# Wide attention: scores made by query and by key, in place of turned probabilities

**Trace summary.** The page is one execution under the profiler, slowest core; times in us unless marked ns, Lnnn a source line. Parts: engine busy times, 40 slices in busy tenths (PEclk is TensorE's granted clock), DMA queues, the critical chain, the costliest instruction groups (busy, mean ns, idle before and its releaser), DMA issues. The chain is left out here.

```text
span 6739.4 us, 95670 instructions
## 1 busy us (share of the span) xinstructions
PE 5110.8 (76%) x28928; PEld 2906.5 (43%) x28940; DVE 3429.7 (51%) x8135; ACT 2340.6 (35%) x4823; POOL 1431.8 (21%) x1606
## 2 busy tenths in 40 slices
PE   5888888837649994589999999985599947886241
PEld 3555454426513332355655656553233323444131
DVE  3877878830147675633333333334476745555501
ACT  2222222113226562344444444431265623443010
POOL 1666666712311110000000000000111101110043
PEclk7999999968869997799999999997699978998566
DMA  3333333215422220000000000000122212221034
GB/s 123 86 88 84 85 89 85 73 42 172 157 56 70 61 57 13 0 25 0 0 0 0 0 0 0 0 0 5 47 70 61 59 27 61 64 63 28 0 111 101
DMA packets 267535, 347.82 MB, mean 52 GB/s; under 512 B 109048, under 2 KB 192122, under 8 KB 262204
## 3 DMA queue, kind: packets, MB, share of 16 engines
q1 hardware_dynamic: 226620, 250.92, 13.9%
q0 software_dynamic: 40704, 94.24, 5.1%
HBM read 252.99 MB, written 90.70 MB: 51 GB/s over the span
## 5 line engine op out<-in xcount | busy, mean ns | idle before, releaser
L2375 DVE TENSOR_REDUCE neg_max<-ps_scores 128x1 f32<-128x512 f32 (+3 forms) x1536 | 917.7, 622 | 577.1 <-PE ps_scores L2021 316.7
L2245 ACT ACTIVATE exps<-ps_scores_T 128x512 f32<-128x512 f32 (+3 forms) x1536 | 798.4, 543 | 869.4 <-PE ps_scores_T L2036 507.8
L1236 POOL DMA_INDIRECT gathered<-kv_table,row_index x768 | 793.0, 1033 | 506.3 <-DVE sampled L1649 235.9
L446 DVE TENSOR_REDUCE neg_max<-ps_scores 128x1 f32<-128x512 f32 x512 | 352.0, 688 | 875.9 <-PE ps_scores L370 875.9
L2021 PE MATMUL ps_scores<-k_stack,q_stack 96*128 96x512 bf16 (+4 forms) x1536 | 571.7, 373 | 116.2 <-DVE neg_max L2375 88.7
L1429 PE MATMUL ps_picked<-ctx_T,kv_parts 128*64 128x512 bf16 x5376 | 613.8, 383 | 8.4 <-DVE ctx_T L1626 5.5
L2036 PE MATMUL ps_scores_T<-q_stack,k_stack 98*128 98x512 bf16 (+4 forms) x1536 | 555.9, 363 | 54.0 <-DMA q_stack<-max_parts 26.4
L379 PEld LDWEIGHTS ps_turned<-diagonal,probs 128*128 128x128 f32 x4096 | 487.6, 192 | 235.8 <-issue 189.0
L379 PE MATMUL ps_turned<-diagonal,probs 128*128 128x128 f32 x4096 | 560.0, 285 | 17.4 <-DVE diagonal L455 2.6
L418 ACT ACTIVATE probs<-ps_scores,neg_max 128x512 f32<-128x512 f32 x512 | 351.4, 686 | 457.0 <-DVE neg_max L446 457.0
L1626 DVE TENSOR_SCALAR ctx_T<-index_all,key_numbers 128x1024 bf16<-128x1024 f16 x896 | 383.4, 490 | 197.1 <-PE ps_picked L1429 146.1
(11 more groups left out here) (429 smaller groups left out, 7840.4 us busy)
## 6 DMA issues: line engine op xcount, KB each, us to landing
index_all<-index_rows SPq DMA_DIRECT2D x224, 256.0 KB, 3.3
q_parts_dram<-q_parts SPq DMA_DIRECT2D x144, 128.0 KB
k_parts_dram<-k_parts SPq DMA_DIRECT2D x144, 128.0 KB
q_stack<-q_parts_dram SPq DMA_DIRECT2D x96, 192.0 KB
k_stack<-k_parts_dram SPq DMA_DIRECT2D x96, 192.0 KB
kv_table<-kv_rows SPq DMA_DIRECT2D x128, 128.0 KB
gathered<-kv_table,row_index POOLq DMA_INDIRECT x768, 2.6
q_stack<-q_parts_dram SPq DMA_DIRECT2D x96, 128.0 KB
```

Source lines behind the costliest of these rows:

```text
L446: nc.vector.tensor_reduce(neg_max[:, s % 4:s % 4 + 1], ps_s[s % 2][:], AX_X, ALU.max, negate=True).then_inc(maxed, 1)
L1236: nc.gpsimd.indirect_dma_start(got[x][:, t, n - pen[hp], h, :], None, table[u][hp // 2], bass.IndirectOffsetOnAxis(ap=row_idx[u][:, t, hp, ...
L2245: nc.scalar.activation(exps[i % 2][:, h, q0:], ps_t[u % 2][:, q0:], ACT.Exp).then_inc(exp_done, 1)
L2375: nc.vector.tensor_reduce(neg_max[ahead[1] % 2][:, u:u + 1], ps_s[u % 2][:, :keys(t)], AX_X, ALU.max, negate=True).then_inc(maxed, 1)
```

**Starting point.**

| what | value |
|---|---|
| time, median of 3 runs | 6733.19 us (6714.18 to 6734.24) |
| profiled execution: its own time, its span | 6741.12 us, 6739.4 us |
| first to last exponential of this stage | 2893.7 to 4502.4 us |
| 3300 to 3700 us, busy: TensorE | 380.45 of 400 us |
| VectorE | 140.29 us |
| ScalarE | 185.36 us |
| GpSimd | 13.88 us |
| granted TensorE clock there | 1.00 |

**Reference program.**

```python
def _L2_xattn_ref(input_Q, input_K, input_V, W_Q, W_K, W_V, W_O):
    ...
    Q = split_heads(input_Q @ W_Q)
    K = split_heads(input_K @ W_K)
    V = split_heads(input_V @ W_V)
    scores = jnp.einsum('bhsd,bhtd->bhst', Q, K) / np.sqrt(D_K)
    attn = jax.nn.softmax(scores, axis=-1)
    value = jnp.einsum('bhst,bhtd->bhsd', attn, V)
    value = value.transpose(0, 2, 1, 3).reshape(b, s, HEADS * D_K)
    return value @ W_O
...
x = x + _L2_xattn_ref(_layernorm(x, axis=-1), ctx_1024, ctx_1024, L2_xattn_W_Q, L2_xattn_W_K, L2_xattn_W_V, L2_xattn_W_O)
```

**Modification.** Each group's scores are made twice. Once by query (128 queries by 512 keys, both heads into two banks), for the maxima only; once by key (128 keys by 512 queries, both heads into two other banks). The negated maxima of a group, 8 columns, are turned by TensorE into rows, split into two bf16 parts, and spread over all partitions by matmuls with a matrix of chosen rows. VectorE adds the spread maxima to the scores by key, ScalarE takes the exponential in place, and TensorE multiplies by v at once. GpSimd adds the four tiles of exponentials; a matmul with ones gives the sums, VectorE inverts them (128 x 512) and GpSimd multiplies the heads' outputs. The output projection is added up group by group in two PSUM banks. The diagonal matrices, the turning of probabilities and the copies of them are gone. Maxima are made two groups ahead, projections three; one bank is shared by six uses per group (turn, two spreads, q, k, v).

```diff
-    U = HG * QT
+    MAX_ROWS = SLOT + 2 * QT
+    AHEAD = 3
+    USES = ("turn", "spread0", "spread1", "q", "k", "v")
+    BEFORE = 2 * AHEAD + 4
...
+        q, k = [sb(f"q{u}", [P, S]) for u in range(4)], [sb(f"k{u}", [P, S]) for u in range(4)]
         v = [sb(f"v{u}", [P, QT, P]) for u in range(2)]
+        exps = [sb(f"exps{i}", [P, HG, S]) for i in range(QT)]
+        max_spread = [sb(f"max_spread{u}", [P, HG, S]) for u in range(2)]
+        total = sb("total", [P, HG, S])
+        recip = sb("recip", [P, S])
+        headsT = [sb(f"heads_T{u}", [P, S]) for u in range(2)]
+        neg_max = [sb(f"neg_max{u}", [P, P]) for u in range(2)]
+        max_parts = sb("max_parts", [MAX_ROWS, P], BF16)
+        chosen = sb("chosen", [MAX_ROWS, 2 * QT, P], BF16)
+        none16 = sb("none16", [MAX_ROWS, P], BF16)
+        ps_s, ps_t, ps_a = psum("ps_scores", 2), psum("ps_scores_T", 2), psum("ps_added", 2)
+        ps_o, ps_m = psum("ps_out", 1), psum("ps_mixed", 1)
...
+                def add_keys(n):
+                    m = no(n)
+                    if not is_first(n):
+                        pool.wait_ge(summed, m)
+                    for i in range(1, QT):
+                        pool.wait_ge(exp_done, m * QT + i + 1)
+                        first = exps[0] if i == 1 else total
+                        nc.gpsimd.tensor_tensor(total[:], first[:], exps[i][:], ALU.add).then_inc(totalled, 1)
+                        pool.drain()
+                def normalise(n):
+                    pool.wait_ge(inverted, no(n) + 1)
+                    to = headsT[n[1] % 2]
+                    nc.gpsimd.tensor_tensor(to[:], to[:], recip[:], ALU.mult).then_inc(normalised, 1)
+                stage_kv(0)
...
+                def project(n, m):
+                    b, g = n
+                    of = C.nT if m == "q" else C.ctxT
+                    for i in range(DK):
+                        ins = nc.tensor.matmul(ps_m[:], W[m][:, i, g * P:(g + 1) * P], of[:, i, batch_cols(b)],
+                                               start=(i == 0), stop=(i == DK - 1))
+                    ins.then_inc(filled, 1)
...
+                def scores(n, t):
+                    m, u = no(n), n[1] % 4
+                    if t == 0:
+                        pe.wait_ge(qk_ready, 2 * m + 2)
+                    if t or not is_first(n):
+                        pe.wait_ge(maxed, m * QT + t)
+                    for h in range(HG):
+                        own = slice(h * HD, (h + 1) * HD)
+                        ins = nc.tensor.matmul(ps_s[:, h * S:(h + 1) * S], q[u][own, t * P:(t + 1) * P], k[u][own, :],
+                                               start=True, stop=True)
+                    ins.then_inc(scored, 1)
+                def turn_max(n):
+                    pe.wait_ge(maxed, (no(n) + 1) * QT)
+                    nc.tensor.transpose(ps_m[:, :P], neg_max[n[1] % 2][:], C.ident[:]).then_inc(filled, 1)
+                def spread_max(n, h):
+                    pe.wait_ge(max_split, no(n) + 1)
+                    for t in range(QT):
+                        ins = nc.tensor.matmul(ps_m[:, t * P:(t + 1) * P], chosen[:, t * HG + h, :], max_parts[:],
+                                               start=True, stop=True)
+                    ins.then_inc(filled, 1)
+                def scores_T(n, i):
+                    m, u = no(n), n[1] % 4
+                    if i or not is_first(n):
+                        pe.wait_ge(shifted, m * QT + i)
+                    for h in range(HG):
+                        own = slice(h * HD, (h + 1) * HD)
+                        ins = nc.tensor.matmul(ps_t[:, h * S:(h + 1) * S], k[u][own, i * P:(i + 1) * P], q[u][own, :],
+                                               start=True, stop=True)
+                    ins.then_inc(scored_T, 1)
+                def attend(n, i):
+                    m = no(n)
+                    pe.wait_ge(exp_done, m * QT + i + 1)
+                    if i == 0:
+                        pe.wait_ge(v_ready, m + 1)
+                        if not is_first(n):
+                            pe.wait_ge(inverted, m)
+                    for h in range(HG):
+                        own = slice(h * HD, (h + 1) * HD)
+                        ins = nc.tensor.matmul(ps_o[own, :], v[n[1] % 2][:, i, own], exps[i][:, h, :], start=(i == 0),
+                                               stop=(i == QT - 1))
+                    ins.then_inc(valued, 1)
+                def sums(n):
+                    m = no(n)
+                    pe.wait_ge(raw_copied, m + 1)
+                    pe.wait_ge(totalled, (m + 1) * (QT - 1))
+                    for h in range(HG):
+                        ins = nc.tensor.matmul(ps_o[h * HD:(h + 1) * HD, :], C.ones[:, :HD], total[:, h, :], start=True,
+                                               stop=True)
                     ins.then_inc(summed, 1)
+                def output(n, half):
+                    b, g = n
+                    if half == 0:
+                        pe.wait_ge(normalised, no(n) + 1)
+                        if g == 0:
+                            if not (isinstance(b, int) and b == 0):
+                                pe.wait_ge(out_taken, b * 2)
+                            for x in range(2):
+                                nc.tensor.matmul(ps_a[:, x * 512:(x + 1) * 512], none16[:],
+                                                 chosen[:, :QT, :].rearrange("r t c -> r (t c)"), start=True, stop=True)
+                    for t in (2 * half, 2 * half + 1):
+                        ins = nc.tensor.matmul(ps_a[:, t * D:(t + 1) * D], headsT[g % 2][:, t * P:(t + 1) * P], wo[:, g, :],
+                                               start=False, stop=True, skip_group_check=True)
+                    ins.then_inc(out_added, 1)
+                def mixed(n, use):
+                    pe.wait_ge(taken, uses(n, use))
...
+                def pair(n):
+                    last, before, following, far = on(n, -1), on(n, -2), on(n, 1), on(n, AHEAD)
+                    for s in range(QT):
+                        scores_T(n, s)
+                        if on(n, 2) is not None:
+                            scores(on(n, 2), s)
+                        if s:
+                            attend(n, s - 1)
+                        elif last is not None:
+                            attend(last, QT - 1)
+                        if s == 0:
+                            if following is not None:
+                                mixed(n, "turn")
+                                turn_max(following)
+                            if before is not None:
+                                output(before, 0)
+                            if last is not None:
+                                sums(last)
+                            if following is not None:
+                                mixed(n, "spread0")
+                                spread_max(following, 0)
+                        if s == 1:
+                            if following is not None:
+                                mixed(n, "spread1")
+                                spread_max(following, 1)
+                            if before is not None:
+                                output(before, 1)
+                            if far is not None:
+                                mixed(n, "q")
+                                project(far, "q")
+                        if s == 2 and far is not None:
+                            mixed(n, "k")
+                            project(far, "k")
+                        if s == 3 and following is not None:
+                            mixed(n, "v")
+                            values(following)
...
+                def take(index, n, m):
+                    act.wait_ge(filled, index + 1)
+                    if at_least(n, 4):
+                        act.wait_ge(scored_T, (no(n) - 3) * QT)
+                    to, by = (q, float(HD) ** -0.5) if m == "q" else (k, 1.0)
+                    nc.scalar.activation(to[n[1] % 4][:], ps_m[:], ACT.Copy, scale=by).then_inc(taken, 1)
                     act.drain().then_inc(qk_ready, 1)
+                def take_values(index, n):
+                    act.wait_ge(filled, index + 1)
+                    if at_least(n, 2):
+                        act.wait_ge(valued, (no(n) - 1) * QT)
+                    nc.scalar.activation(v[n[1] % 2][:].rearrange("p t c -> p (t c)"), ps_m[:], ACT.Copy).then_inc(taken, 1)
+                    act.drain().then_inc(v_ready, 1)
+                def take_spread(index, n, h):
+                    act.wait_ge(filled, index + 1)
+                    if at_least(n, 2):
+                        act.wait_ge(shifted, (no(n) - 1) * QT)
+                    nc.scalar.activation(max_spread[n[1] % 2][:, h, :], ps_m[:], ACT.Copy).then_inc(taken, 1)
+                    act.drain().then_inc(spread, 1)
+                def exp(n, i):
+                    act.wait_ge(shifted, no(n) * QT + i + 1)
```

(186 more changed lines are left out.)

103 lines of the change are left out of this document (15 added, 88 removed).

**Effect.** The edit saved 1.8% of the run time.

The kernel after takes 6608.04 us (median of 4 runs, 6597.47 to 6612.12) against 6731.92 us for the kernel before in the same comparison: ratio 0.9816, 95% interval 0.980 to 0.9832, 124 us less. The profiled execution took 6611.86 us, its span is 6609.9 us.

The account below looks back on a forecast made before the run. TensorE was taken to bound the attention stage: 19.7 us of work plus 3.4 us of waiting gives 23.1 us a group, 2.0 less than now, 128 us less over 64 groups; predicted 6605 us, range 6480 to 6750.

Parts of the forecast that it names:

- The likeliest case: Whole kernel: it becomes faster, chance 0.70, against 0.08 for within 0.3% and 0.22 for slower.
- TensorE bounds the stage: Attention stage: TensorE, busy 380.45 of 400 us at a granted clock of 1.00, sets the pace.
- A pair of matmuls costs 0.91 us, in scores too: Scores: eight pairs, one matmul per array half, at the product with v's 0.91 us, 7.3 against 5.5 us a group.
- TensorE's work falls by 5.4 us a group: Attention stage: turning -8.75 us, scores +1.8, sums +0.9, small matmuls about +0.7, leaving 19.7 us a group.
- TensorE idle for 3.4 us a group: Attention stage: 3 us a group idle from the reciprocal, first product with v and shared bank, 0.4 us other waits.
- The durations read off shapes: VectorE about 14 us a group, its 512-column reciprocal 3.4 us; GpSimd some 8 us, 2.3 us per 1,024-column addition, off the path.
- The way to the other side: Pairs alternating with full-array matmuls don't overlap, cost 1.38 us each: 26 us a group, about 6790 us; slower had chance 0.22.

**Why the prediction was right.**

The prediction gave 6605 us in a range of 6480 to 6750; measured were 6608.04 us. The likeliest case came true, but that the point is off by only 3 us is luck: two large errors cancelled.

**The main cause.** The kernel is 124 us faster because TensorE, which sets the pace of the attention stage, has less work in each of its 64 groups, and neither its waiting nor its clock takes the gain back. Over a batch of eight groups, 204.16 us before and 187.83 us after, its work per group fell from 24.3 to 21.7 us, its waiting rose from 1.2 to 1.8 us, and the granted clock went from 1.00 to 0.99: 2.0 us a group less. Turning the probabilities, 560.0 us of TensorE's busy time in the stage, is gone. In its place stand a second set of scores, cheap because the scores of two heads run on two halves of the array at once, and small matmuls. Of the time saved, 1.5 us a group is given back where the first product with v waits for the reciprocal.

**TensorE bounds the stage: right.** It is busy 21.43 of 23.22 us in a group of the kernel after. With the reciprocal replaced by a constant of the same size in 0.69 us, the kernel took 6487.06 us and TensorE was busy 395.73 of 400 us; with GpSimd's additions halved it took 6610.71 us, no change.

**A pair of matmuls costs 0.91 us, in scores too: right in kind, low by 4 to 11%.** The price was read from the product with v of the kernel before, 233.8 us / 64 / 4, where four pairs run on end. In the kernel after each pair stands between other pieces, and pairs take 0.95 to 1.01 us from start to the next start. With both heads on the same rows a pair took 1.82 us, and the kernel 6951.14 us, 343 us more than the kernel after. The Trainium skill, "TensorEngine Tiling (Array Packing)", section "Theoretical Speedup", gives up to two times for a dimension of 64 or less; the runs agree, 1.82 / 0.96 = 1.9 times.

**TensorE's work falls by 5.4 us a group: too much, it fell by 2.6 us.** The step that failed was to price the new work at 0.91 us a pair and to leave everything else at its old price. From start to start in a group of either timeline, the turning that went was worth 8.7 us, as forecast. But the scores grew by 2.6 us, from 5.2 to 7.8 (forecast 1.8); the product with v, now four pieces, from 3.6 to 4.0 us (forecast no change); the projections of q, k and v, now three pieces, from 5.3 to 5.8 us (no change); and the output projection, once 14 us in a batch and now two pieces in every group, from 1.75 to 2.2 us (no change). The sums took 1.0 us (0.9) and the small matmuls 0.6 us (0.7). These are 5.6 us of new work against 3.4 forecast. What is left, 0.5 us, is short waits inside these pieces before, and after them one group in a batch that is slower at a granted clock of 0.93.

**TensorE idle for 3.4 us a group: too high by 1.6 us.** The wait for the reciprocal, counted as part of that, was real: 93.7 us over the stage, 1.5 us a group. The further waits, for the shared bank ahead of the q projection above all, come to 0.3 us together. With the constant in place of the reciprocal nearly all idle time went, 121 us. The sum also counted some waiting twice: its 3.4 us were added to what was left of the 25.1 us, and that held 1.2 us of waiting already. So the forecast of 5.4 us less work and 3.4 us more waiting, 2.0 us less, met 2.6 us less work and 0.6 us more waiting, 2.0 us less.

**The durations read off shapes: right.** The reciprocal of 512 columns was put at 3.4 us from the slope between 16 and 32 columns, 6.5 ns a column; measured, 3357 ns. VectorE has 13.1 us a group (14 forecast), GpSimd 8.3 us (8), its addition of 1,024 columns 2349 ns (2.3 us), and stays off the path. The Trainium skill, "VectorE: DVE Perf Modes", section "First, the fixed hardware budget", says that the reciprocal divides by iteration with a repeat count of 8. That it iterates no run shows. In the trace it costs about 6 times the 1.0 ns a column of an addition, (1209 - 692) / 512, where 692 ns is an addition of 512 columns in another stage.

**The way to the other side** (pairs that don't overlap between full-array matmuls, at 1.38 us each, about 6790 us) did not happen. What it would have cost is shown by the 6951.14 us with eight of the thirteen pairs forced to follow one another. The timeline of the kernel before could have ruled it out, and shows where the 1.38 us, a mean, came from:

```profile
3533.94 1.13 PE L370 MATMUL ps_scores<-k,q 64*128 64x512 f32 x4
3535.00 2.44 PE L379 MATMUL ps_turned<-diagonal,probs 128*128 128x128 f32 x16
3537.37 1.57 PE L370 MATMUL ps_scores<-k,q 64*128 64x512 f32 x4
3538.87 2.05 PE L379 MATMUL ps_turned<-diagonal,probs 128*128 128x128 f32 x16
3540.85 1.66 PE L370 MATMUL ps_scores<-k,q 64*128 64x512 f32 x4
3542.43 2.05 PE L379 MATMUL ps_turned<-diagonal,probs 128*128 128x128 f32 x16
```

The first four records of scores, one matmul for each head, take 1.06 us to the next piece, right beside full-array matmuls. The others take 1.50 and 1.58 us; in the same places a group earlier the timeline has the second matmul's weight load wait for an exponential.

**What the prediction did not see.** It took the old stage as bound by TensorE's work alone, so that turning less should be worth its time. With three quarters of the turning left out of the kernel before, and nothing else changed, the stage took 1614.9 us instead of 1608.7 us. Two things took the gain. At the full clock a group without its output projection took 21.63 instead of 23.64 us: TensorE's busy time fell by 4.1 us, but its waiting, for diagonals and copies, rose by 2.1 us. And TensorE's granted clock, 1.00 in the kernel before, was lower in 41 of 63 groups; at 0.86 and 0.80 they took 24.17 and 25.84 us with the same records and the same waiting, and all of these groups together some 120 us more than at the full clock (an estimate, from the time of a group there). The mean clock was 0.90. With three quarters of the copies left out as well a group at the full clock took 21.12 us and the stage 1551.9 us, still 73 us above the 1478.5 us of the change. The kernel after keeps its gain: it has one long wait a group, 1.45 us, and a clock of 0.99. The diagonals and the copies were not taken away whole in any run, so what their going is worth by itself is not shown.

**What to carry to other kernels.**

Before you price a removal by the busiest engine, look how close the next chain stands, and what waiting does to the clock: here TensorE was 95% busy, and leaving out three quarters of its turning (6.5 of 25.5 us) won 2.0 us of a group where the clock stayed full, and nothing over the stage, because it stayed full in only a third of the groups. Compare groups of equal clock before you conclude that a piece of work was free. Doing work twice can pay when the second copy fills an idle half of the array and removes a trip through two other engines. Price what is new or cut into pieces by the distance from start to start of a piece that stands alone in the timeline, about 0.1 us more each here. And look for the one shared bank whose reader is slow: here a 3.4 us reciprocal that holds a PSUM bank costs 121 us of the whole.

**What the runs showed of the hardware.**

- Less work for TensorE can lower its clock: in the old stage the granted clock was 1.00, and 0.90 with three quarters of the turning left out, when TensorE waited for diagonals and copies instead (100.8 and 96.4 us). Groups of the same 75 records then took 21.63 us at a clock of 1.00, 24.17 us at 0.86 and 25.84 us at 0.80. In the kernel after, whose one long wait a group lasts 1.45 us, it stayed at 0.99.
- Two matmuls of 64 rows and 512 columns on different halves of the array take 0.96 us together, and 1.82 us on the same half. They overlap beside full-array matmuls too, 0.97 us behind a projection.
- A reciprocal costs 6.3 ns a column on VectorE, (3357 - 353) / 480, from the 128x32 one of the kernel before, which reads SBUF, and the 128x512 one of the kernel after, which reads PSUM.
